# A vision tower with two mixture-of-experts layers: matmuls of small works reordered by row count, first router's choice by maxima, filler matmuls, three moves in VectorE's order

### What is the reference?

```python
scores = jnp.sqrt(jax.nn.softplus(flat @ gate_w))            # 1152 tokens x 8 experts
_, indices = jax.lax.top_k(scores + gate_bias, K)            # K = 2
weights = jnp.take_along_axis(scores, indices, axis=1)
weights = weights / jnp.clip(weights.sum(axis=-1, keepdims=True), 1e-06)
combine = zeros((N, E)).at[arange(N)[:, None], indices].add(weights)
y = silu(min(flat @ w1s, 10)) * clip(flat @ w3s, -10, 10) @ w2s       # shared, width 768
h = silu(min(flat @ w1[e], 10)) * clip(flat @ w3[e], -10, 10)         # for each expert e
routed = sum over e of combine[:, e] * (h @ w2[e])
out = y + routed
```

### What does the change do?

1. Odd works: the eight matmuls of a work are reordered from 128, 64, 128, 64, 128, 64, 128, 64 rows to 128, 128, 64, 64, 64, 64, 128, 128.
2. First router: the rank of each expert by all 64 comparisons of a token is replaced by two searches for the maximum (ties go to the lower expert); the running counts over 9 tiles, nine dependent additions, are done in four steps of doubling distance. VectorE fills three pads and a priority row for it before the scores.
3. TensorE's count products stand ahead of one more gate/up unit than before.
4. Fillers (`keep`): 26, 22, 24, 12 and 18 matmuls whose results nobody reads, at five places.
5. VectorE: the split of the first even work's weights goes behind `places`, `prior`, `share`, `weights` and three accumulations. In the tail the copy of the last work's outputs goes ahead of two more units.

```diff
@@ TensorE, odd works
-                for mat in range(2):
-                    dst = bank[2 * mat + half][:, 0:LH]
-                    nc.tensor.matmul(dst, XL[:, 0:WT], w[:, 2 * mat, cols], start=True, stop=False)
-                    last = nc.tensor.matmul(dst, XL[0:64, WT:2 * WT], w[0:64, 2 * mat + 1, cols], start=False,
-                                            stop=True)
+                for i, rows in enumerate(((P, 64), (64, P))[half]):
+                    two = int(rows == 64)
+                    for mat in range(2):
+                        last = nc.tensor.matmul(bank[2 * mat + half][:, 0:LH], XL[0:rows, two * WT:(two + 1) * WT],
+                                                w[0:rows, 2 * mat + two, cols], start=(i == 0), stop=(i == 1))
@@ TensorE, order and fillers
+            def keep(at, n):
+                for _ in range(n):
+                    nc.tensor.matmul(bank[at][:, 0:256], WAh[:, 0:P], WAh[:, 0:256], start=True, stop=True)
             embed(3, (6,))
+            pe.wait_ge(split_hi, 1)
+            keep(7, 26)
             transposes(0, 0)
...
-            e_gate_up(pe, 0, 0, 0, 0, range(2, FC0))
+            e_gate_up(pe, 0, 0, 0, 0, range(2, 4))
+            keep(5, 22)
+            e_gate_up(pe, 0, 0, 0, 0, range(4, 5))
             pe.wait_ge(r_sel, 1)
             ... (the two count products)
+            e_gate_up(pe, 0, 0, 0, 0, range(5, FC0))
             e_gate_up(pe, FC0, 0, 0, 1)
             e_down(pe, 0, 0, 0, 0, True, 16)
             e_down(pe, FC0, 1, 0, 0, True, 16)
             e_gate_up(pe, 2 * FC0, 0, 0, 2, range(AHEAD))
+            keep(7, 24)
             e_rows(pe, 1)
...
+            keep(2, 12)
             transposes(2, 0)
+            keep(2, 18)
@@ VectorE, first router
-                nc.vector.tensor_scalar(sel[:], rt[5][:], 1.5, None, ALU.is_lt).then_inc(r_own, 1)
+            def first_of(x, out):
+                over = [P, TILES, E0]
+                own.link(nc.vector.tensor_reduce(top[:], te(x), AX.X, ALU.max))
+                own.link(nc.vector.tensor_tensor(te(out), te(x), top[:].unsqueeze(2).to_broadcast(over), ALU.is_equal))
+                own.link(nc.vector.tensor_tensor(te(out), te(out), prio[:].unsqueeze(1).to_broadcast(over), ALU.mult))
+                own.link(nc.vector.tensor_reduce(top[:], te(out), AX.X, ALU.max))
+                own.link(nc.vector.tensor_tensor(te(out), te(out), top[:].unsqueeze(2).to_broadcast(over), ALU.is_equal))
+            def choose(keys):
+                first, second, rest = rt[5][:], rk[0][:, 0:TILES * E0], rk[1][:, 0:TILES * E0]
+                first_of(keys, first)
+                own.link(nc.vector.scalar_tensor_tensor(out=rest, in0=first, scalar=TAKEN, in1=keys, op0=ALU.mult,
+                                                        op1=ALU.add))
+                first_of(rest, second)
+                nc.vector.tensor_tensor(sel, first, second, ALU.add).then_inc(r_own, 1)
                 dve.wait_ge(r_own, 1)
-                own.link(nc.vector.tensor_scalar(selsum[:, 0:E0], sel[:, 0:E0], 0.0, None, ALU.mult))
-                for t in range(TILES):
-                    ins = nc.vector.tensor_tensor(selsum[:, (t + 1) * E0:(t + 2) * E0], selsum[:, t * E0:(t + 1) * E0],
-                                                  sel[:, t * E0:(t + 1) * E0], ALU.add)
+                for i, (a, b) in enumerate(((0, 1), (1, 2), (2, 1), (1, 2))):
+                    back = E0 << i
+                    ins = nc.vector.tensor_tensor(scan[b][:, PAD:], scan[a][:, PAD:],
+                                                  scan[a][:, PAD - back:PAD - back + TILES * E0], ALU.add)
@@ VectorE, order
             low(1, 2)
+            priorities()
             scores()
-            compare(u, E0)
-            choose()
+            choose(u)
...
             e_dve(dve, FC0, 1, CHW, None, {1: wide_parts, 2: lone_parts, 3: experts})
-            e_split_low(nc.vector, dve, 2)
             places()
             prior()
+            own.link(nc.vector.tensor_scalar(rt[5][:], sel, -2.0, 2.0, ALU.mult, ALU.add))
             share(sc, E0, comb[:], True)
             weights()
             for t0, t1, at in SHARED_ADD[0:3]:
                 e_acc(dve, t0, t1, at, t1)
+            e_split_low(nc.vector, dve, 2)
             e_dve(dve, 2 * FC0, 0, CHW, 3, these=range(AHEAD))
...
-            e_dve(dve, TAIL_U, 0, CHW, downs(WORKS - 1), these=range(AHEAD, FC0 - 1))
+            e_dve(dve, TAIL_U, 0, CHW, downs(WORKS - 1), these=range(AHEAD, AHEAD + 1))
             e_copy(dve, WORKS)
-            e_dve(dve, TAIL_U, 0, CHW, None, these=range(FC0 - 1, FC0))
+            e_dve(dve, TAIL_U, 0, CHW, None, these=range(AHEAD + 1, FC0))
```

More of the change, by code:

```diff
@@ L107 @@
 VCOLS = 112
+PAD = E0 * E0
+TAKEN = -3e38
 SPLIT_AT = (1, 2, 4, 5)
@@ L209, in tower @@
         rsum = [sb(f"rsum{i}", [P, TILES]) for i in range(2)]
-        sel = sb("sel", [P, TILES * E0])
-        selsum = sb("selsum", [P, (TILES + 1) * E0])
+        scan = [sb(f"scan{i}", [P, PAD + TILES * E0]) for i in range(3)]
+        sel, selsum = scan[0][:, PAD:], scan[2][:, PAD - E0:]
+        prio = sb("prio", [P, E0])
+        top = sb("top", [P, TILES])
         count = sb("count", [P, E0])
@@ L1125, in _ @@
             router(3 * D, E0, range(6, 9), rt_z)
-            e_gate_up(pe, 0, 0, 0, 0, range(2, FC0))
+            e_gate_up(pe, 0, 0, 0, 0, range(2, 4))
+            keep(5, 22)
+            e_gate_up(pe, 0, 0, 0, 0, range(4, 5))
             pe.wait_ge(r_sel, 1)
-            nc.tensor.matmul(bank[7][:, 0:(TILES + 1) * E0], const[:, C_ONE:C_ONE + P], selsum[:], start=True,
+            nc.tensor.matmul(bank[7][:, 0:(TILES + 1) * E0], const[:, C_ONE:C_ONE + P], selsum, start=True,
                              stop=False)
-            nc.tensor.matmul(bank[7][:, 0:TILES * E0], const[:, C_BEFORE:C_BEFORE + P], sel[:], start=False,
+            nc.tensor.matmul(bank[7][:, 0:TILES * E0], const[:, C_BEFORE:C_BEFORE + P], sel, start=False,
                              stop=True).then_inc(r_pos, 1)
+            e_gate_up(pe, 0, 0, 0, 0, range(5, FC0))
             e_gate_up(pe, FC0, 0, 0, 1)
@@ L1943, in scores, with te @@
                     row[:, R_GB:R_GB + E0].unsqueeze(1).to_broadcast([P, TILES, E0]), ALU.add))
-            def choose():
-                nc.vector.tensor_scalar(sel[:], rt[5][:], 1.5, None, ALU.is_lt).then_inc(r_own, 1)
-                dve.wait_ge(r_own, 1)
-                own.link(nc.vector.tensor_scalar(selsum[:, 0:E0], sel[:, 0:E0], 0.0, None, ALU.mult))
-                for t in range(TILES):
-                    ins = nc.vector.tensor_tensor(selsum[:, (t + 1) * E0:(t + 2) * E0], selsum[:, t * E0:(t + 1) * E0],
-                                                  sel[:, t * E0:(t + 1) * E0], ALU.add)
-                    if t < TILES - 1:
+            def te(x):
+                return x.rearrange("p (t e) -> p t e", e=E0)
@@ new lines, in priorities @@
+            def priorities():
+                for x in scan:
+                    own.link(nc.vector.memset(x[:, 0:PAD], 0.0))
+                own.link(nc.vector.tensor_reduce(prio[:], const[:, C_LOW:C_LOW + E0 * E0].rearrange(
+                    "p (e j) -> p e j", j=E0), AX.X, ALU.add))
+                own.link(nc.vector.tensor_scalar(prio[:], prio[:], -1.0, float(E0), ALU.mult, ALU.add))
+            def first_of(x, out):
[5 more added lines that the diff above has]
+                own.link(nc.vector.tensor_tensor(te(out), te(out), top[:].unsqueeze(2).to_broadcast(over), ALU.is_equal))
@@ new lines, in choose @@
+            def choose(keys):
[5 more added lines that the diff above has]
+                nc.vector.tensor_tensor(sel, first, second, ALU.add).then_inc(r_own, 1)
+                dve.wait_ge(r_own, 1)
+                for i, (a, b) in enumerate(((0, 1), (1, 2), (2, 1), (1, 2))):
+                    back = E0 << i
+                    ins = nc.vector.tensor_tensor(scan[b][:, PAD:], scan[a][:, PAD:],
+                                                  scan[a][:, PAD - back:PAD - back + TILES * E0], ALU.add)
+                    if i < 3:
@@ L1956, in choose @@
                         ins.then_inc(r_sel, 1)
-            def te(x):
-                return x.rearrange("p (t e) -> p t e", e=E0)
             ee = [P, E0, E0]
@@ L1981, in slots @@
                                                  count[:].unsqueeze(1).to_broadcast([P, TILES, E0]), ALU.add))
-                own.link(nc.vector.tensor_tensor(slot[:], slot[:], sel[:], ALU.mult))
+                own.link(nc.vector.tensor_tensor(slot[:], slot[:], sel, ALU.mult))
                 own.step(nc.vector.tensor_reduce(smx[:], te(slot[:]), AX.X, ALU.max))
```

### Where does the old version spend its time?

One profiled execution on the slowest core, in us unless ns is written; L12 is line 12 of the kernel. 1 busy time (PEld: TensorE's weight loads), 2 busy tenths in 40 slices (PEclk: granted clock), 3 DMA queues, 4 the chain that ended last, 5 costly groups with the idle time before them and its releaser, 6 DMA issues.

```text
span 562.7 us, 8707 instructions
## 1 busy us (share of the span) xinstructions
PE 506.5 (90%) x3058; PEld 440.1 (78%) x3058; DVE 349.2 (62%) x834; ACT 229.4 (41%) x488; POOL 179.7 (32%) x161
## 2 busy tenths in 40 slices
PE   8699868959999999999999669999897788999996
PEld 6698768945796796696697659887675778999995
DVE  1665768492554553563662386699995766666665
ACT  0347481221451451452341115894761255253432
POOL 1403103720415525434434002488662200031300
PEclk9999997988999999999999959999897799999999
DMA  8750000662776577577663314000110200000001
GB/s 323 252 216 1 2 1 22 229 208 93 241 284 228 186 302 256 161 300 271 209 217 104 101 34 155 1 2 2 27 53 0 79 0 1 1 1 1 1 1 65
DMA packets 20972, 65.11 MB, mean 116 GB/s; under 512 B 5504, under 2 KB 13072, under 8 KB 17984
## 3 DMA queue, kind: packets, MB, share of 16 engines
q1 hardware_dynamic: 18864, 60.30, 30.2%
q0 software_dynamic: 2064, 4.24, 2.0%
HBM read 56.74 MB, written 7.79 MB: 115 GB/s over the span
## 4 chain that ended last, share of the span: by engine, by line
PE 69%; DVE 17%; ACT 5%; DMA 4%; issue 3%; SPq 1%; DVEq 0%; POOLq 0%; ACTq 0%
PE psum L760 13%; PE psum L538 10%; PE psum L816 9%; PE psum L778 5%; PE psum L777 5%; PE psum L1226 4%; PE psum L555 3%; PE psum L1241 2%; PE psum L1008 2%; DMA stage<-wa 2%; PE psum L1258 2%; PE psum L1283 2%; DVE AT L2242 2%; PE psum L1069 2%; PE psum L562 2%
## 5 line engine op out<-in xcount | busy, mean ns | idle before, releaser
L909 DVE TENSOR_SCALAR a0t<-psum 128x256 f32<-128x256 f32 (+1 forms) x84 | 40.4, 481 | 67.8 <-PE psum L778 27.9
L816 PE MATMUL psum<-w0d,a0h 128*128 128x192 f32 x408 | 71.8, 333 | 2.8 <-DVE a0h L916 2.8
L816 PEld LDWEIGHTS psum<-w0d,a0h 128*128 128x128 f32 x408 | 67.7, 194 | 3.5 <-DVE a0h L916 3.5
L866 POOL TENSOR_TENSOR w0l<-stage,w0h 128x768 fp32r<-128x768 f32 x18 | 33.4, 1855 | 83.7 <-DMA homes<-YO,XR 30.7
L538 PE MATMUL psum<-X,w1h 128*128 128x384 f32 x144 | 49.6, 345 | 1.7 <-DVE a1hf L693 1.7
L1648 POOL DMA_INDIRECT homes<-YO,XR x25 | 24.2, 967 | 63.9 <-DVE YO L957 61.9
L633 ACT ACTIVATE a1s<-psum 128x384 f32<-128x384 f32 x36 | 17.6, 491 | 52.3 <-PE psum L538 52.2
L884 ACT ACTIVATE psum<-psum 128x384 f32<-128x384 f32 x18 | 8.6, 476 | 72.5 <-PE psum L778 72.5
L538 PE MATMUL psum<-X,w1t 128*128 128x384 f32 x144 | 37.3, 339 | 0.0
L693 DVE TENSOR_TENSOR a1hf<-psum,a1s 128x384 f32<-128x384 f32 x36 | 20.0, 557 | 27.5 <-ACT a1s L633 27.3
L555 PE MATMUL psum<-d,a1hh 128*128 128x384 f32 x108 | 32.0, 355 | 3.2 <-DVE a1hl L657 1.9
(11 more groups left out here) (294 smaller groups left out, 1309.0 us busy)
## 6 DMA issues: line engine op xcount, KB each, us to landing
stage<-moe0w SPq DMA_DIRECT2D x19, 1536.0 KB, 7.8
w0d<-moe0d SPq DMA_DIRECT2D x19, 576.0 KB, 5.8
stage<-moe1w SPq DMA_DIRECT2D x4, 1056.0 KB, 5.2
marked_rows<-zero SPq DMA_DIRECT2D x3, 868.5 KB, 13.2
patch<-patches SPq DMA_DIRECT2D x3, 768.0 KB, 8.8
G<-homes SPq DMA_DIRECT2D x6, 288.0 KB, 4.4
XR<-marked_rows SPq DMA_DIRECT2D x8, 192.0 KB, 5.4
patch<-patches SPq DMA_DIRECT2D x3, 384.0 KB, 5.6
```

The source lines that it names most:

```text
L816: last = nc.tensor.matmul(dst, h, W0[par]["down"][:, fc, :], start=(fc == these[0]), stop=(fc == these[-1]))
L866: engine.tensor_tensor(w["l"][:, mat, :], src, w["h"][:, mat, :].bitcast(F32), ALU.subtract).then_inc(done, 1)
L909: nc.vector.tensor_scalar(A0["t"][fc % 2][:, 0:width], bank[2 + fc % 2][:, 0:width], LIMIT, -LIMIT, ALU.min, ALU.max).then_inc(S0["clip_re ...
```

### How long did it take before?

| | |
|---|---|
| time, median of 3 (range) | 563.86 us (563.68 to 564.96) |
| profiled execution, its span | 564.51 us, 562.7 us |
| busy: PE, DVE, ACT, POOL | 506.5, 349.2, 229.4, 179.7 us |
| chain that ended last, by engine | PE 69%, DVE 17%, ACT 5%, DMA 4%, issue 3% |
| granted PE clock, mean | 0.954 |
| 160 to 180 us (works) | PE busy 20.00 of 20.00 us, clock 1.00, DMA share 0.63 |
| 20 to 30 us (embedding, first transposes) | clock 0.83 |
| 85 to 95, 115 to 125, 125 to 135 us (router to first work) | clock 0.84, 0.84, 0.65 |
| 330 to 345 us (first products of layer 1) | clock 0.77 |
| 20 matmuls of line 1226, at 330.71 us and at 348.71 us | 6.60 us, 3.60 us |
| 24 and 78 matmuls of line 987, at 26.55 us and at 7.80 us | 5.58 us, 13.22 us |

### Faster or slower?

Change in run time: -4.6%.

The changed kernel takes 538.44 us (median of 4, 536.45 to 538.78) against 563.77 us (median of 4, 563.48 to 564.96): a ratio of 0.954, 95% interval 0.9513 to 0.9567, 25.3 us less. Its profiled execution took 538.3 us with a span of 536.5 us and a mean granted clock of 0.989.

A forecast was written before the change was run, and what follows sets the result against it. TensorE, busy all the time at full clock through the works, was taken to bound the kernel there. Savings of 9.5 + 7 + 6.5 = 23 us, a little less for collisions of transfers, gave 542 us, range 533 to 553 us.

The forecast's parts named there:

- The odd works: Odd works' products on TensorE: 8 row-count changes cut to 2, 0.19 us each over 9 works; 10.3 us, counted as 9.5.
- The head, up to the first work: Embedding and router up to the first work: scatter over 3 us earlier, VectorE's split no longer delaying accumulation; 7 us less.
- an embedding at full clock: Embedding, ahead of the router: running at full clock saves 1.3 us, part of the scatter's earlier start.
- the scatter's end and the load of the rows: Before the first work: these set its start once the split no longer holds up the accumulation; 7 us for the stretch.
- The tail: Last copy of outputs, ahead of layer 1: about 5 us earlier, of which TensorE's own last products leave 4.5 us.
- the danger of fillers: All 102 fillers: they stall the path and row changes cost nothing, about 567 us; slower was given 0.03.
- Fillers before layer 1: First products of layer 1: fillers let them run at full clock, up to 3 us less, counted as 2.
- collisions: Whole kernel: colliding transfers take a little off the 23 us sum, giving 542 us.
- The part behind the start of layer 1: Attention behind layer 1's first products: claimed unchanged.

### Why was the prediction right, and where its terms were off?

**The odd works (predicted 9.5 us less, from 0.19 us per change of row count).** Right in mechanism and near in size, and the main cause of the outcome: 10.3 of the 24.4 us by which layer 1 starts earlier. The forecast worked out 10.3 and counted 9.5 without saying why. TensorE is busy without a gap through the works, and each time a product over 128 rows is followed by one over 64, or the reverse, the next weight load doesn't run under the product before it: the loads stood idle for 0.55 us ahead of each product but the first before, and do so at two places per work after. The eight products of a work take 5.55 us in place of 6.53. Put back alone in the changed kernel, the old order cost 10.5 us on the way to layer 1 (548.6 us in all); put alone into the kernel before, the new order brought it from 561.9 to 551.3 us. With none, two and four changes per work the products took 5.16, 5.55 and 5.94 us, a straight line of 0.195 us per change, and the version with none (the 64 rows filled with zeros to 128) used a different token block in neighbouring products and one bank for each pair, so neither reuse of the loaded operand nor the alternation of banks is what saves. The Trainium skill says on its page "TensorEngine Tiling (Array Packing)", Key Properties, that changing the tiling mode, and not only the tile, drains the engine. If the change between the `128*128` and the `64*128` of these loads is such a change of mode, the traces agree, at 0.19 us each; that it is a drain, no run here shows. The Trainium skill's page "TensorE: Matmul & The Clock Gate", Part 2, "Step-by-step: what each phase is for", says that weight loads are pulled ahead of running matmuls where the row groups don't conflict or the load goes to the background weight buffer. Here the loads run under the product before between products of equal row count and not at a change.

**The head, up to the first work (predicted 7 us less).** Measured 9.7 us. The scatter started 4.0 us earlier, 2.0 of it by an embedding at full clock (0.8 to 2.0 over all traces, where 1.3 was forecast) and 1.8 by the shorter choice (with the old choice alone the way to layer 1 was 1.9 us longer). The forecast that the scatter's end and the load of the rows would then set this point held: the chain runs along GpSimd's scatter, whose last indirect transfer starts at 110.84 us and lands 4.75 us later. What was left out is what stands behind the rows' transposes: twelve products that took 4.2 us at the lower clock level (granted clock 0.50 from 126 to 131 us) and now take 1.95 us, and VectorE's two products, which no longer come after the accumulations. From the transposes to the first work's products it was 6.2 us and is 2.2. With the split of weights put back ahead of the small steps, VectorE waited for the weights again, the first work started 5.4 us later and the kernel took 544.5 us; without any filler the first work started 4.3 us later, and the kernel took 542.5 us.

**The tail (predicted 4.5 us less, as the last copy of outputs comes ahead of two units of other work).** Right. Between the first odd work and the last copy 14.8 us are saved, 10.3 of them by the row order; 4.5 remain. With the copy alone put back, it came 4.6 us later, and layer 1 7.1 us later: the scatter behind the copy then took 4.29 us to land in place of 2.31, and 18 fillers, slowed by a fallen clock, stood 0.9 us in the way. That is what the forecast named as the danger of fillers; it came about only there.

**Fillers before layer 1 (predicted 2 us less).** Wrong: no saving can be told. The first 20 products do run in 3.84 us in place of 6.60, but the third group of products then waits 1.96 us for VectorE, where it followed TensorE's own work before. From the first product to the fourth group it is 17.4 us in one trace of the changed kernel (306.30 to 323.73) and 19.0 in the other (306.30 to 325.28), where the clock fell in that wait; it was 18.0 before (330.71 to 348.71). The term was read from the granted clock and not from which wait ends last.

**The sum.** 21 us were forecast up to the start of layer 1's products and 24.4 were measured (9.7, 10.3 and 4.5 by the parts above). With 2 us for the fillers behind that and a little off for collisions the forecast was 542 us, 22 us less; the median fell by 25.3. The head was undersized by 2.7 us and the row order by 0.8, the fillers before layer 1 oversized by 2, so that errors of opposite sign brought the sum nearer than its terms. The part behind the start of layer 1, forecast as unchanged but for those fillers, took 1.8 us less in the first trace (230.2 against 232.0) and 0.5 less in the second, within its spread of 5 us over all traces. The parts, each undone alone, add up to 30.0 us (10.5, 4.45, 5.5, 7.1, 1.9 and 0.5), more than the 24.4 us of all together. Row order and copy do add up on the way to the last copy (10.3 and 4.6 of 14.8 us); the excess lies in the head and behind the last copy, where waits lengthen once one part is missing, and the clock, a transfer or a filler adds to it. A sum of single undoings overstates a change whose parts hold each other up.

### What carries over to other kernels?

Where TensorE is the bound and a contraction leaves a remainder of 64 rows, put products of equal row count next to each other, also across accumulation groups, or fill the remainder with zeros to 128 rows: the filled rows took no time here, each change took 0.19 us. Fillers paid here only where products that set the end followed the wait (those of the embedding and the twelve before the first work); before layer 1 they only moved the wait, and where the data came at another time they stood in the way. Ask of each group what starts behind it. In an engine that works in order, put small steps that others wait for ahead of a large one that itself waits for a transfer.

### What did the runs show of the hardware?

- A matmul over 64 rows takes as long as one over 128: a work with the remainder over 64 rows at two changes took 5.55 us, with 128 rows throughout 5.16 us, and with four changes 5.94 us. Two changes are worth 0.39 us from four to two, and the same from two to the kernel with none, so nothing is left for the rows. The records agree (shortest 482 ns for 64 rows, 486 for 128).
- A wait costs twice: in the run with the split put back the twelve products behind the longer wait took 4.07 us in place of 1.95, at a granted clock of 0.52 in place of 1.00. Of the 5.4 us by which the first work came later, 3.3 are the wait and 2.1 the clock.
- The scatter of 128 rows per indirect transfer goes at 1.27 us each on GpSimd (0.96 us busy, 0.30 us issue); 18 of them take 23 us, and the chain between router and first work now runs along them.
- The last part of the kernel, the same in all versions but the two with more fillers in it, took between 227.4 and 232.5 us in the profiled executions. One cause is the clock: 20 products took 3.85 us in one trace of the changed kernel and 5.41 in the other, behind the same wait of 1.96 us. The spread is more than most single effects here, so they had to be read from the start of the stage that follows them.
